# A fused perceiver layer: one merged wait ahead of the attention-times-values matmuls, an exponential and a copy swapped on ScalarE, and one residual step moved later on VectorE

**Trace summary.** How to read it: one execution, slowest core, us unless ns; L and a number is a source line. 1 busy time by engine, 2 the same in 40 slices (tenths; PEclk the granted TensorE clock), 3 DMA queues, 4 the chain that set the end, 5 groups by cost and what they waited for, 6 DMA issues and landing times. The chain is left out here.

```text
span 638.8 us, 18040 instructions
## 1 busy us (share of the span) xinstructions
PE 546.2 (86%) x6270; PEld 475.7 (74%) x6271; DVE 401.3 (63%) x1300; ACT 349.9 (55%) x642; POOL 124.9 (20%) x210
## 2 busy tenths in 40 slices
PE   0969999999999999999999999999998864107995
PEld 0956779898988888898989888898977753106995
DVE  0356667768686877778676868777675443503664
ACT  0235657475756666676757566666756533003552
POOL 4001111202112020212021111202021000271444
PEclk9969999999999999999999999999999786556999
DMA  8600000000000000000000000096000000023330
GB/s 242 182 0 10 9 4 8 11 3 8 0 8 0 8 0 8 8 0 8 0 8 0 8 0 8 0 242 227 2 3 1 2 2 0 16 103 97 94 80 10
DMA packets 25920, 22.69 MB, mean 36 GB/s; under 512 B 4038, under 2 KB 22001, under 8 KB 25888
## 3 DMA queue, kind: packets, MB, share of 16 engines
q1 hardware_dynamic: 22352, 18.43, 10.4%
q0 software_dynamic: 1808, 3.82, 1.9%
q10 hardware_dynamic: 1728, 0.01, 0.2%
HBM read 15.94 MB, written 6.84 MB: 36 GB/s over the span
## 5 line engine op out<-in xcount | busy, mean ns | idle before, releaser
L717 ACT ACTIVATE probs<-clipped 128x512 f32<-128x512 f32 x64 | 40.3, 630 | 61.9 <-DVE clipped L895 61.8
L433 PE MATMUL bank<-lat_t,attn_weights 128*128 128x128 f32 x512 | 73.9, 290 | 0.3 <-DVE t_lo L879 0.2
L486 PE MATMUL bank<-h_t,attn_weights 128*128 128x128 f32 x512 | 69.8, 281 | 1.0 <-DVE h_t L873 0.6
L433 PEld LDWEIGHTS bank<-lat_t,attn_weights 128*128 128x128 f32 x512 | 63.9, 196 | 3.9 <-DVE lat_t L873 0.5
L486 PEld LDWEIGHTS bank<-h_t,attn_weights 128*128 128x128 f32 x512 | 63.8, 196 | 2.0 <-issue 1.0
L886 DVE SCALAR_TENSOR_TENSOR qk_t<-bank,phi_exp 128x512 f32<-128x512 f32 x64 | 44.2, 690 | 27.7 <-ACT phi_exp L727 27.4
L895 DVE TENSOR_SCALAR clipped<-bank 128x512 f32<-128x512 f32 x64 | 44.0, 688 | 20.6 <-PE bank L421 20.5
L879 DVE TENSOR_TENSOR t_lo<-bank,t_hi 128x512 fp32r<-128x512 f32 x64 | 44.0, 687 | 15.2 <-ACT t_hi L692 13.9
L723 ACT ACTIVATE neg_relu<-bank 128x512 f32<-128x512 f32 x64 | 38.3, 598 | 27.3 <-PE bank L486 27.2
L692 ACT ACTIVATE t_hi<-bank 128x512 fp32r<-128x512 f32 x64 | 38.2, 597 | 24.4 <-PE bank L433 24.4
L1191 POOL TENSOR_TENSOR rstd_in<-var_in,minus_half 128x3 f32<-128x3 f32 x16 | 13.8, 864 | 183.3 <-DVE var_in L835 176.6
(11 more groups left out here) (187 smaller groups left out, 1265.0 us busy)
## 6 DMA issues: line engine op xcount, KB each, us to landing
slots_dram<-empty_record SPq DMA_DIRECT2D x1, 3084.0 KB, 15.8
ctx_in<-in_ctx_dram SPq DMA_DIRECT2D x16, 128.0 KB, 2.1
e_w<-in_L_ffn_w_dram SPq DMA_DIRECT2D x1, 2048.0 KB, 21.4
attn_weights<-slots_dram SPq DMA_DIRECT2D x24, 64.5 KB, 2.1
o_l<-slots_dram SPq DMA_DIRECT2D x24, 64.0 KB, 1.9
state<-in_x_dram SPq DMA_DIRECT2D x1, 960.0 KB, 9.4
e_w<-in_L_xattn_Wq_dram SPq DMA_DIRECT2D x1, 512.0 KB
e_w<-in_L_xattn_Wkv_dram SPq DMA_DIRECT2D x1, 512.0 KB
```

What stands on the lines that cost most here:

```text
L433: last = mm(bank[:, m * P:(m + 1) * P], absorbed[:, 4 * k + m, :], lat_t[:], start=True, stop=True)
L486: last = mm(bank[:, m * P:(m + 1) * P], w[:, c * P:(c + 1) * P], h_t[:], start=True, stop=True)
L717: nc.scalar.activation(probs[:, b, c * 512:(c + 1) * 512], clipped[:, n % 2, :], ACT.Exp, scale=SCALE).then_inc(probs_ready, 1)
```

**Starting point.**

| what | before |
|---|---|
| time, median of 3 | 640.52 us |
| the profiled execution: its time, its span | 640.52 us, 638.8 us |
| TensorE, matmuls: busy over the span | 546.2 us (86%) |
| VectorE, ScalarE, GpSimd: busy over the span | 401.3 us (63%), 349.9 us (55%), 124.9 us (20%) |
| TensorE in the stretch from 60 to 480 us: busy | 412.00 of 420.00 us |
| VectorE, ScalarE in the same stretch: busy | 304.56 us, 274.59 us |
| TensorE's causal scores (L505) in the step of the rows below | from 319.08, 1.16 us long |
| value copy to `v_x` (L681), exponential to `probs` (L717), mean of one | 590 ns, 630 ns |

**Reference program.**

```python
# cross-attention
attn = jnp.einsum('bhnd,bhsd->bhns', q, k) * scale
attn = jax.nn.softmax(jnp.clip(attn, -11.0, 11.0), axis=-1)
out = jnp.einsum('bhns,bhsd->bhnd', attn, v)
x = x + out.transpose(0, 2, 1, 3).reshape(b, n, INNER) @ Wo + bo
...
# linear attention (a causal scan), then the MLP
num = jnp.einsum('bhd,bhde->bhe', q_t, kv)
den = jnp.einsum('bhd,bhd->bh', q_t, ksum) + 1e-06
...
x = x + (jax.nn.gelu(h2 @ w1 + b1, approximate=False) @ w2 + b2)
...
# mixture of experts: out += mask(top_idx == e) * (relu(x @ w1[e] + b1[e]) @ w2[e] + b2[e])
```

**Patch.** Three lists are edited. On TensorE, x_pv 0 now waits for all four exponentials and all four value copies of its pair, where before it waited for three exponentials and for the copies of the first half of the heads, and x_pv 2 waited for the rest. On ScalarE the last exponential comes ahead of the last value copy. On VectorE f_finish comes after the first causal mask and l_normalise, and directly ahead of x_finish.

```diff
             def x_pv(g, q):
                 bank, filled = chunk(XB, ("heads", q), g)
-                if q % 2 == 0:
-
-                    pe.wait_ge(probs_ready, g * (2 * BG) + 3 + q // 2)
-                    in_sbuf(XF, [("V", b, q // 2) for b in range(BG)], g)
+                if q == 0:
+                    pe.wait_ge(probs_ready, g * (2 * BG) + 2 * BG)
+                    in_sbuf(XF, [("V", 0, 0), ("V", 0, 1), ("V", 1, 0), ("V", 1, 1)], g)
...
                 on(lf, l_values, 1)
+                on(xf, x_exp, 1, 1)
                 on(xf, x_values, 1, 1)
-                on(xf, x_exp, 1, 1)
...
                 on(xf, x_clip, 0, 1)
-                on(f, f_finish)
                 on(lf, l_mask, 0)
                 on(lb, l_normalise)
+                on(f, f_finish)
                 on(xb, x_finish)
                 on(f, r_normalise)
                 on(xf, x_clip, 1, 0)
```

**Predicted.** The prediction took TensorE as the limit: 640.5 + 11 (f_finish moved) + 7 (x_pv 0 waiting for the copy) gave about 658.5 us, lowered to 657.5 for possible hiding in existing waits; range 649 to 664 us, chance of slower 0.91.

**Outcome.** Run time went up by 3.3%.

The change made the kernel slower: 661.01 us median (660.27 to 662.13, four runs) against 640.04 us (638.45 to 640.6, four runs) of the kernel before, measured beside it; the ratio is 1.0334, 95% interval 1.0307 to 1.0359. The profiled execution took 659.63 us, with a span of 657.9 us against 638.8 us.

What follows compares the result with a forecast made beforehand.

Steps and rivals of the forecast that it cites:

- TensorE is the limit, so a new wait lengthens the step almost in full: Pipeline: TensorE is busy in 412.00 of 420.00 us, so whatever makes it wait longer lengthens the step almost in full.
- f_finish leaves a gap and delays x_finish, z_r and the clip by 0.8 to 1.0 us, in 12 steps, about 11 us: VectorE: moved f_finish no longer fills idle time before the mask; TensorE loses 0.8 to 1.0 us in 12 of 20 steps.
- TensorE would lose this time at the last scores, which wait for the clip: TensorE's last scores: they already waited for the clip at 324.84 us, so its slip costs 0.8 to 1.0 us a step.
- x_pv 0 waits 0.4 to 0.6 us for the copy in the 16 pairs, about 7 us: TensorE's x_pv 0: the value copy, now after the exponential, ends about 328.7 us, adding 0.4 to 0.6 us of waiting.
- x_pv 2 would gain nothing from the wait taken off it: TensorE's x_pv 2: the wait it loses had long been met and gives nothing back.
- Part of the delay may hide in waits that exist already: Whole kernel: existing waits may absorb part of the delay, so 657.5 us is forecast instead of about 658.5.
- The strongest way to the other side: VectorE and last scores: idle time absorbs f_finish, earlier exponential saves at most 0.4 us over 12 steps; 636 us, faster 0.04.

**Why the prediction was right on the direction and the main causes, and where it was off.**

The main cause of the 21.0 us is that f_finish, a chain of five dependent VectorE instructions of 1.80 us, was taken out of a stretch in which VectorE waits for TensorE's causal scores and put into the chain of VectorE's results that TensorE waits for (x_finish, which adds the result of cross-attention, then the gate's input z_r, then the clip of a score tile). With that move alone the kernel took 652.21 us against 640.6 us, 11.6 us of the loss. The second cause is that the last value copy was put behind the last exponential and the first attention-times-values piece (x_pv 0) was made to wait for it: these two edits without the move took 648.11 us, 7.5 us. The two add up within the noise: a full step of the pipeline, with all its stages in flight, grew by 0.77 us with the first, by 0.47 us with the second and by 1.22 us with both.

- **TensorE is the limit, so a new wait lengthens the step almost in full.** This held. Its busy time stayed at 545.5 us (before 546.2), and the new waits, 9.2 us for the gate's input z_r, 8.0 us for the copy and 3.1 us more at the end of the pipeline, sum to 20.3 us, against 19.1 us between the two profiled spans and 21.0 us between the medians.
- **f_finish leaves a gap and delays x_finish, z_r and the clip by 0.8 to 1.0 us, in 12 steps, about 11 us.** The mechanism held and the size was near. In the step that was read VectorE stood idle for 1.35 us before the mask and everything from x_finish on was 0.76 us late, so TensorE waited 9.2 us in the 12 full steps. The term left out the end of the pipeline: there the wait for z_r grew from 7.7 to 10.8 us. The two errors nearly cancel, so it is partly luck that about 11 us came so near the 11.6 us measured.
- **TensorE would lose this time at the last scores, which wait for the clip.** This place was wrong: it lost it one piece earlier, at the transpose of z_r, which waited up to 0.8 us, while the wait at the scores stayed at 3.1 us. With that transpose moved behind the last scores the kernel took 654.17 us instead of 652.21 us, and the wait stood at the scores (15.9 us instead of 3.1). So VectorE's whole chain is late, and not z_r alone.
- **x_pv 0 waits 0.4 to 0.6 us for the copy in the 16 pairs, about 7 us.** The mechanism held: 0.44 us in the full step that was read. Some of the other waits were longer, up to 0.9 us while the pipeline filled, and 15 of them sum to 8.0 us. With the merged wait alone the kernel took 643.4 us, 1.9 us of it in three such early waits for the exponential; with ScalarE's order alone it took 640.46 us, no loss. A full step grew by 0.10 us with the merged wait alone, by nothing with the order alone and by 0.47 us with both. That x_pv 2 would gain nothing from the wait taken off it held too: in the kernel before no piece of x_pv waited for ScalarE.
- **Part of the delay may hide in waits that exist already, so 657.5 us was forecast rather than the sum of 658.5.** This step failed. The old waits for the clip (3.1 us) and for the value copies (2.8 to 2.9 us) stayed as they were, and the two halves measured apart add to 19.1 us. The time lay above the sum, at 661.01 us, still in the range.
- **The strongest way to the other side, an earlier mask and exponential that fill VectorE's idle time and end TensorE's waits.** The mask did come 0.60 us earlier (329.83 less the 9.49 us between the two steps is 320.34, before 320.94), but no wait of TensorE hung on it, and VectorE's idle time moved ahead of the mask (1.35 us) instead of taking in f_finish. The exponential could not come earlier: with the new order it waited 1.07 us for its clip, and with ScalarE's order alone the kernel gained nothing (640.46 us).

The Trainium skill, page "PSUM — Partial Sum Buffer", section "Engine vs sequencer instructions", says that the queues of ScalarE, VectorE and GpSimd are strictly first in, first out. The trace agrees: in the kernel after, f_finish's first instruction began at 330.69 us, behind the mask and l_normalise, although VectorE had stood idle for 1.35 us before the mask and the instruction's inputs were there (the kernel before began it 0.11 us after the start of the causal scores, here it began 2.12 us after).

**What to carry to other kernels.**

In a pipeline of fixed lists, busy share doesn't say where a chain of small dependent instructions may go: VectorE was busy for 304.56 of 420.00 us, and still a move of 1.80 us of its work cost 11.6 us, because it left the time in which the engine had to wait anyway. Before two waits are merged, look at which of the merged producers ends last after all the other edits; here the merged wait cost 2.8 us alone, the swapped order nothing beyond the noise (0.4 us), and both together 7.5 us. The wait that a trace names may be only the first late link met: moving the waiting transpose alone moved the wait to the next piece, and the time did not fall (654.17 us against 652.21).

**What the runs showed of the hardware that was not expected.**

l_normalise's one VectorE instruction (f_z) takes 0.24 us longer when GpSimd's addition of the bias row (zf_b) runs beside it. Both rows of the kernel before:

```profile
321.55 0.58 DVE L841 TENSOR_SCALAR f_z<-zf,mv_z,rstd_z 128x128 f32<-128x128 f32 x1
321.59 0.46 POOL L1219 TENSOR_TENSOR zf_b<-zf,b_row 128x128 f32<-128x128 f32 x1
```

The median of its 16 instances was 580 ns before, and 338 ns after, where GpSimd adds only when f_finish is through, so that the two no longer meet. With f_finish moved alone it was 339 ns, with the merged wait alone 580 ns. The move thus gives some of its loss back: as an estimate from these medians, x_finish would have been 1.00 us late instead of 0.76 in the step that was read. The Trainium skill, page "SBUF — State Buffer", section "SBUF: two separate sides", says that VectorE and GpSimd share one pair of ports as an exclusive lock: of two instructions that use it, the one that starts first holds it to its end, and the other blocks. The trace agrees only in that one of the two is slowed: f_z is recorded 0.04 us ahead of zf_b and is the one that takes longer, while zf_b took 456 ns in the median before and 460 ns after. No run here shows whether the lock is what slows f_z.
